# Two loading queues, later layer-1 weights, and idle products at the start of a two-layer adjacency kernel

## The edit

Wq and Wk are loaded whole, two consecutive rows per partition (2 KB pieces) in place of four transfers with 1 KB rows; the same permutation of rows in both leaves the fold the same. Wk and the first pair of x tiles are issued by ScalarE's queue, the others by SyncE's. Layer 1's weights are issued behind half of the mask and x, into a place of their own, and are scaled and cut behind rel of the first half. TensorE makes 12 products of the identity before the fold and 5 behind it, whose results are overwritten. Values 0 wait for high parts alone first, then for the low ones, tile by tile; the passes come in that order.

```diff
+BEFORE_G = 2        # as many pairs as T // 4 was
+WARM = 12
+WARM_ON = 5
...
-            for c in range(C):
-                for w, src in enumerate((wq0, wk0)):
-                    sp.dma_start(w0[:, w, c], wview(src)[:, c]).then_inc(w0_in[c], 16)
+            sp.dma_start(w0[:, 0], eview(wq0)).then_inc(w0_in, 16)
             sp.dma_start(w0[:, 2], wview(wv0)).then_inc(wv0_in, 16)
-            for p in range(PAIRS):
-                ...
-            (w1in and bqc, bkc loaded here)
+            for p in range(1, PAIRS):
+                load_xT(sp, p)
...
                 if h == 0:
                     sp.dma_start(xs[:], xv).then_inc(x_in, 16)
+                    for w, src in enumerate((wq1, wk1, wv1)):
+                        sp.dma_start(w1in[:, w], wview(src)).then_inc(w1_in, 16)
+                    ...
```

TensorE:

```diff
-            pe.wait_ge(consts, 6)
-            for c in range(C):
-                pe.wait_ge(w0_in[c], 16 * 2)
-                for m in range(C):
-                    last = mm(PS[:, SUMS + m, 0:D], w0[:, 0, c, m * P:(m + 1) * P], w0[:, 1, c, :],
-                              start=(c == 0), stop=(c == C - 1))
+            def warm_up():
+                pe.wait_ge(consts, 6)
+                for n in range(WARM):
+                    mm(PS[:, SUMS, 0:P], ident[:], ident[:], start=True, stop=True)
+            def stay_warm():
+                for n in range(WARM_ON):
+                    mm(PS[:, bank(JOBS[0]), 0:P], ident[:], ident[:], start=True, stop=True)
+            def fold_weights():
+                pe.wait_ge(w0_in, 16 * 2)
+                for c in range(C):
+                    for m in range(C):
+                        last = mm(...)
+                last.then_inc(setup_pe, 1)
...
-                    pe.wait_ge(xT_low, C * (p + 1))
                     to = start_job(("v0", p))
                     for i in range(2):
-                        for c in range(C):
-                            t = 2 * p + i
-                            last = three_passes(...)
+                        t = 2 * p + i
+                        for r in range(2):
+                            for c in range(C):
+                                if i == 0:
+                                    pe.wait_ge(xT_low if r else xT_high, C * p + c + 1)
+                                for k in range(2 - r):
+                                    last = mm(to[:, i * D:(i + 1) * D], xT[:, r, c, t * P:(t + 1) * P],
+                                              wv0T[:, k, c, :], start=(r == c == k == 0), stop=(r == 1 and c == C - 1))
...
+            warm_up()
+            fold_weights()
+            stay_warm()
             pe.wait_ge(wv0_low, 1)
-            values0(0)
+            values0(range(BEFORE_G))
             pe.wait_ge(setup_low, 1)
             project_g(0)
-            values0(1)
+            values0(range(BEFORE_G, PAIRS))
```

ScalarE, and VectorE in the same manner (A0 cut behind the first pair of x; layer 1's weights behind rel of the first half):

```diff
+            act.dma_start(w0[:, 1], eview(wk0)).then_inc(w0_in, 16)
+            load_xT(act, 0)
...
             high_xT(0)
-            high_xT(1)
             act.wait_ge(setup_pe, 1)
             act.activation(A0[:, 0], PS[:, SUMS:SUMS + C, 0:D], ACT.Copy).then_inc(setup_high, 1)
-            high_xT(2)
-            high_xT(3)
+            for p in range(1, PAIRS):
+                high_xT(p)
...
-            (w1 high parts cut here)
             high_v0(range(BEFORE_G, PAIRS))
...
                 high_half(G[:, 0, m, :], ("G", 1, m))
+            high_w1()
             negate_mask(0)
```

```diff
             mask_rel(0)
             for m in range(C):
                 low_half(G[:, 1, m, :], G[:, 0, m, :], ("G", 1, m))
+            scale_q()
             norm_out(0)
-            residual(0, range(TH))
+            residual(0, range(2))
+            low_w1()
+            residual(0, range(2, TH))
             mask_rel(1)
```

More of the change, by code:

```diff
@@ L71, in job_list @@
 def job_list():
-    jobs = [("v0", p) for p in range(T // 4)]
+    jobs = [("v0", p) for p in range(BEFORE_G)]
     jobs += [("G", 0, m) for m in range(C)]
-    jobs += [("v0", p) for p in range(T // 4, T // 2)]
+    jobs += [("v0", p) for p in range(BEFORE_G, T // 2)]
     jobs += [("rel", 0, m) for m in range(T)]
@@ L226, in build @@
             [("sq", [P, SQ, HALF], F32)])
-        pt, nr, rel, xT, v0l, k1, G, _, x1Tb = overlay(
+        pt, nr, rel, xT, v0l, k1, G, _, x1Tb, _, w1in = overlay(
             2 * HPG * T * GQ + NRING * N,
@@ L237, in build @@
              ("G", [P, 2, C, HALF], F32R)],
-            [("before_x1Tb", [P, 2 * T * HALF], F32), ("x1Tb", [P, 2, C, HALF], F32R)])
+            [("before_x1Tb", [P, 2 * T * HALF], F32), ("x1Tb", [P, 2, C, HALF], F32R)],
+            [("before_k1", [P, 2 * T * HALF + 2 * C * N + T * D], F32), ("w1in", [P, 3, C, D], F32)])
         stats = sb("stats", [P, T, 6])
@@ L265, in build @@
         rT = k0[:, 1, 0:GQ]
-        w0, w1in = [pt[:, 0, k, 0:6].rearrange("p (w c) d -> p w c d", c=C) for k in range(2)]
+        w0 = pt[:, 0, 0, 0:6].rearrange("p (w c) d -> p w c d", c=C)
         passed = sem("passed")
-        w0_in = [sem(f"w0_in{c}") for c in range(C)]
+        w0_in = sem("w0_in")
         w1_in = sem("w1_in")
@@ L392, in load_first_q, with load_xT @@
                       .then_inc(qs_in[0][j], 16)
+        eview = lambda w: w.rearrange("(p c) d -> p c d", c=C)
+        def load_xT(eng, p):
+            cols = slice(2 * p * P, 2 * (p + 1) * P)
+            eng.dma_start(xTin[:, :, cols], xTv[:, :, cols]).then_inc(xT_in[p], 16)
         @block.sync
         def _(sp):
-            for c in range(C):
-                for w, src in enumerate((wq0, wk0)):
-                    sp.dma_start(w0[:, w, c], wview(src)[:, c]).then_inc(w0_in[c], 16)
+            sp.dma_start(w0[:, 0], eview(wq0)).then_inc(w0_in, 16)
             sp.dma_start(w0[:, 2], wview(wv0)).then_inc(wv0_in, 16)
-            for p in range(PAIRS):
[L402 to L406, removed]
-                for c in range(C):
-                    sp.dma_start(dst[:, c:c + 1], src[c * P:(c + 1) * P].rearrange("(p a) -> p a", a=1)) \
-                      .then_inc(w1_in, 16)
+            for p in range(1, PAIRS):
+                load_xT(sp, p)
             for h in range(2):
@@ L417, in _ @@
                     sp.dma_start(xs[:], xv).then_inc(x_in, 16)
+                    for w, src in enumerate((wq1, wk1, wv1)):
+                        sp.dma_start(w1in[:, w], wview(src)).then_inc(w1_in, 16)
+                    for dst, src in ((bqc, bq1), (bkc, bk1)):
+                        for c in range(C):
+                            sp.dma_start(dst[:, c:c + 1], src[c * P:(c + 1) * P].rearrange("(p a) -> p a", a=1)) \
+                              .then_inc(w1_in, 16)
             sp.dma_start(wo[:], wview(wo1)).then_inc(wo_in, 16)
@@ L581, in three_passes @@
                 return last
-            pe.wait_ge(consts, 6)
-            for c in range(C):
-                pe.wait_ge(w0_in[c], 16 * 2)
-                for m in range(C):
-                    last = mm(PS[:, SUMS + m, 0:D], w0[:, 0, c, m * P:(m + 1) * P], w0[:, 1, c, :],
-                              start=(c == 0), stop=(c == C - 1))
-            last.then_inc(setup_pe, 1)
+            def warm_up():
[9 more added lines that the diff above has]
+                    for m in range(C):
+                        last = mm(PS[:, SUMS + m, 0:D], w0[:, 0, c, m * P:(m + 1) * P], w0[:, 1, c, :],
+                                  start=(c == 0), stop=(c == C - 1))
+                last.then_inc(setup_pe, 1)
             def project_g(h):
@@ L603, in project_g, with values0 @@
                                 last.then_inc(bank_filled, 1)
-            def values0(h):
-                for p in range(h * PAIRS // 2, (h + 1) * PAIRS // 2):
-                    pe.wait_ge(xT_low, C * (p + 1))
+            def values0(pairs):
+                for p in pairs:
                     to = start_job(("v0", p))
                     for i in range(2):
-                        for c in range(C):
-                            t = 2 * p + i
-                            last = three_passes(to[:, i * D:(i + 1) * D],
-                                                lambda r: xT[:, r, c, t * P:(t + 1) * P],
-                                                lambda k: wv0T[:, k, c, :], c == 0, c == C - 1)
+                        t = 2 * p + i
+                        for r in range(2):
+                            for c in range(C):
+                                if i == 0:
[3 more added lines that the diff above has]
+                                              wv0T[:, k, c, :], start=(r == c == k == 0), stop=(r == 1 and c == C - 1))
                     last.then_inc(bank_filled, 1)
+            warm_up()
+            fold_weights()
+            stay_warm()
             pe.wait_ge(wv0_low, 1)
-            values0(0)
+            values0(range(BEFORE_G))
             pe.wait_ge(setup_low, 1)
             project_g(0)
-            values0(1)
+            values0(range(BEFORE_G, PAIRS))
```

(33 more changed lines are left out.)

## The computation

```
# B, N, D, H = 8, 1024, 256, 8; all float32
def layer0(x, adj, Wq, Wk, Wv):
    q, k, v = x @ Wq.T, x @ Wk.T, x @ Wv.T
    rel = adj.T[None] * (q @ k.T)
    rel = rel / norm(rel, axis=2, keepdims=True)
    return rel @ v

def layer1(x, adj, Wq, bq, Wk, bk, Wv, bv, Wo, bo):      # 8 heads of 32
    q, k, v = x @ Wq + bq, x @ Wk + bk, x @ Wv + bv
    scores = q @ k.T / sqrt(32) + (1 - adj) * -1e9
    return (softmax(scores) @ v) @ Wo + bo

x = layernorm(x + layer0(x, adj, ...), eps=1e-5)
x = layernorm(x + layer1(x, adj, ...), eps=1e-5)
```

## The kernel as it stood

| what | value |
|---|---|
| time, median of 3 runs | 234.82 us (233.9 to 235.22) |
| the profiled execution's own time | 233.59 us |
| its span on the slowest core (core 3) | 231.2 us |
| spans of the eight cores | 228.3 to 231.2 us |
| granted clock of the cores | 0.988 to 1.000 |
| busy: PE, DVE, ACT, POOL | 216.8, 173.8, 160.2, 69.5 us |
| chain that ended last, by engine | PE 80%, ACT 6%, DVE 4%, DMA 2%, POOL 2% |
| DMA, 0 to 6, 6 to 12, 12 to 18 us | 133, 248, 299 GB/s |
| DVE, low part of the first two xT tiles | 9.30 to 10.06 us |

### Its profile

The page is one execution under the profiler, slowest core; times in us unless marked ns, Lnnn a source line. Parts: engine busy times, 40 slices in busy tenths (PEclk is TensorE's granted clock), DMA queues, the critical chain, the costliest instruction groups (busy, mean ns, idle before and its releaser), DMA issues.

```text
span 231.2 us, 4729 instructions; the slowest of 8 cores (228.3 to 231.2 us)
## 1 busy us (share of the span) xinstructions
PE 216.8 (94%) x1774; PEld 169.6 (73%) x1774; DVE 173.8 (75%) x320; ACT 160.2 (69%) x283; POOL 69.5 (30%) x89
## 2 busy tenths in 40 slices
PE   1699999999999979989999999999999999999991
PEld 1599889988899868666777777777777767667780
DVE  0368883369653648899899889898998878986864
ACT  2446876059380536799998989989989869976610
POOL 8100592038701640006031031130310410470352
PEclk9999999999999999999999999999999999999997
DMA  5999970000024432871010010010110100010012
GB/s 136 235 299 316 320 148 4 3 0 0 3 52 105 107 91 58 203 173 53 8 48 23 11 43 17 21 51 3 40 30 9 51 14 0 0 48 3 0 48 91
DMA packets 14501, 16.55 MB, mean 72 GB/s; under 512 B 2960, under 2 KB 11152, under 8 KB 14480
## 3 DMA queue, kind: packets, MB, share of 16 engines
q1 hardware_dynamic: 14384, 16.13, 25.9%
q10 hardware_dynamic: 96, 0.13, 0.2%
HBM read 8.39 MB, written 1.05 MB: 41 GB/s over the span
## 4 chain that ended last, share of the span: by engine, by line
PE 80%; ACT 6%; DVE 4%; DMA 2%; POOL 2%; issue 1%; SPq 1%; ACTq 1%; POOLq 0%; DVEq 0%
PE PS L757 25%; PE PS L580 21%; PE PS L771 12%; PE PS L728 12%; PE PS L678 3%; DMA xTin<-in_xT 2%; PE PS L600 2%; PE PS L791 2%; POOL QO L485 2%; ACT nr L984 2%; ACT rel L928 1%; ACT sq L932 1%; ACT x L960 1%; DVE nr L1194 1%; PE PS L639 1%
## 5 line engine op out<-in xcount | busy, mean ns | idle before, releaser
L1194 DVE CUSTOM_DVE_ANT_0 nr<-PS,negmask 128x1024 f32<-128x1024 f32 x64 | 77.7, 1217 | 3.3 <-PE PS L728 1.8
L984 ACT ACTIVATE nr<-nr,least 128x1024 f32<-128x1024 f32 x64 | 73.5, 1149 | 7.2 <-DVE least L1194 6.4
L757 PEld LDWEIGHTS PS<-ident,nr 128*128 128x128 f32 x512 | 56.1, 141 | 21.3 <-issue 12.8
L757 PE MATMUL PS<-ident,nr 128*128 128x128 f32 x512 | 69.4, 278 | 1.4 <-ACT nr L984 0.9
L728 PE MATMUL PS<-KS,QS 128*128 128x512 f32 x128 | 45.1, 433 | 1.2 <-DVE vs L1159 1.2
L1279 DVE COPY pt<-PS 128x512 f32<-128x512 f32 x56 | 38.6, 689 | 9.8 <-PE PS L757 9.5
L1015 ACT ACTIVATE pt<-PS 128x512 f32<-128x512 f32 x64 | 37.9, 593 | 10.8 <-PE PS L757 10.8
L514 POOL TENSOR_TENSOR rrow<-rowsum,minus 128x8 f32<-128x8 f32 (+1 forms) x8 | 12.5, 1561 | 77.6 <-ACT nr L984 77.6
L771 PE MATMUL PS<-pt,vs 128*32 128x256 f32 x448 | 30.2, 385 | 0.0
L580 PE MATMUL PS<-v0h,rel 128*128 128x256 f32 x128 | 23.8, 284 | 0.0
L771 PEld LDWEIGHTS PS<-pt,vs 128*32 128x32 f32 x448 | 11.6, 109 | 15.0 <-issue 10.0
(11 more groups left out here) (102 smaller groups left out, 256.3 us busy)
## 6 DMA issues: line engine op xcount, KB each, us to landing
negmask<-in_adj SPq DMA_DIRECT2D x4, 1024.0 KB, 14.0
KS<-k SPq DMA_DIRECT2D x16, 128.0 KB
QS<-QO SPq DMA_DIRECT2D x48, 32.0 KB, 1.9
KS<-k SPq DMA_DIRECT2D x22, 64.0 KB, 2.0
xTin<-in_xT SPq DMA_DIRECT2D x4, 256.0 KB, 7.0
xs<-in_x SPq DMA_DIRECT2D x1, 1024.0 KB, 16.0
QS<-qlo SPq DMA_DIRECT2D x24, 32.0 KB, 1.9
out<-x SPq DMA_DIRECT2D x3, 256.0 KB, 2.4
```

The source lines that it names most:

```text
L757: last = nc.tensor.transpose(PS[:, turn_bank((half, u)), i * P:(i + 1) * P], nr[:, u % NRING, t * P:(t + 1) * P], ident[:])
L984: act.activation(nr[:, u % NRING], nr[:, u % NRING], ACT.Exp, bias=least[:, u:u + 1], scale=-1.0, accum_out=rowsum[:, u:u + 1]).then_inc(p ...
L1194: v.tensor_tensor_reduce(out=nr[:, u % NRING], in0=PS[:, k:k + 2].rearrange("p k n -> p (k n)"), in1=negmask[:, q0 // P + qi], scale=1.0, ...
```

## On the chip

New time over old: 0.9866, so faster.

The changed kernel takes 231.07 us (median) against 234.44 us for the kernel before in the same comparison: a ratio of 0.9866, 95% interval 0.9835 to 0.9897, that is 3.4 us less by the medians and 3.1 us (2.4 to 3.9) by the ratio. The slowest core's span went from 231.2 to 228.8 us, the profiled execution's own time from 233.59 to 230.99 us.

The account below looks back on a forecast made before the run. The prediction took the kernel as bound by its start: issue of weights and first x pair, two cuts, then gapless TensorE. An earlier start and faster TensorE, 1.5 + 1.7 = 3.2 us, gave 231.6 us, range 229.8 to 233.8 us.

Parts of the forecast that it names:

- Values take 2.97 instead of 4.64 us, 1.7 us from idle products.: First values on TensorE: idle products ahead give back 1.7 us, 24 products taking 2.97 us as later, not 4.64.
- The fold of Wq and Wk gets faster, x is issued sooner, values start 1.5 us earlier.: Kernel start: fold about 2.2 us, ending near 7; x issued 1 to 2 us sooner; values start near 8.7, not 10.21.
- High parts of x used before the low ones exist.: First values: using high parts before low ones exist helps values start near 8.7 us instead of 10.21; no size of its own.
- The late cut of layer 1's weights costs nothing.: Layer 1's weights: their cut, 1.89 us on VectorE, moves to where VectorE and ScalarE have slack, and costs nothing.
- TensorE keeps its gapless order, so the end moves by the same: Behind the first values: TensorE works on without gaps, so the end moves by the same 3.2 us, to 231.6 us.

## Afterwards

### Why the prediction came close, and where it was wrong

The main cause of the gain is TensorE's rate in its first 15 us. Before the change, the 24 products of the first values (x with Wv, for two pairs of tiles) took 4.22 us to the start of G, the job behind them, on average over the cores, and over 4 us on six of eight; after it 3.04 us, and over 4 us on none. Idle products alone (of the identity, with results that are overwritten), put into the kernel before, made it faster by 0.7% (0.9932); taking them out of the changed kernel cost 1.5 us (232.53 against 231.07 us). TensorE on core 5 of the kernel before, and on core 2 of the same kernel with idle products alone:

```profile
9.42 5.12 PE L580 MATMUL PS<-wv0T,xT 128*128 128x256 f32 x24 [0.80 <-DVE xT L1049]
...
11.13 3.04 PE L582 MATMUL PS<-wv0T,xT 128*128 128x256 f32 x24 [1.01 <-DVE xT L1055]
```

The same products in the same order take 5.12 us on the one and 3.04 us on the other, though its x came 1.7 us later, so that no wait for operands explains the difference. On two cores of the kernel before the granted clock itself shows the loss. TensorE in windows on core 6 (busy, passes, granted clock, DMA share, GB/s):

```profile
9.00:10.00 1.00, 0.00 (x0) 1.00 1.02 340
10.00:11.00 1.00, 0.27 (x1) 0.70 1.10 385
11.00:12.00 1.00, 1.00 (x6) 0.50 1.09 370
12.00:13.00 1.00, 1.00 (x7) 0.50 1.08 215
13.00:14.00 1.00, 1.00 (x7) 0.60 0.91 265
14.00:15.00 1.00, 1.00 (x11) 1.00 1.04 369
```

It had done its last pass of the fold at 7.46 us and stood still until 10.73 us; the clock fell to 0.50, the 1.2 GHz level, and the values ran at it until about 13.8 us. In the changed kernel no core shows a granted clock below 1.00 between 8 and 18 us. The 12 idle products ahead of the fold and the 5 behind it were not tried apart. With none of them, the values followed the fold without a standstill on two cores and still took 4.1 us to the start of G, so that filling the stretch behind the fold is not all that counts. The Trainium skill has the two levels in "TensorE: Matmul & The Clock Gate", Part 1: an idle array runs at 1.2 GHz by default and activity releases it to 2.4 GHz; the trace agrees, with 0.50 behind the stretch of standing still.

Point by point, the prediction against the runs:

- **Total.** Forecast 231.6 us (3.2 less), measured 231.07 (3.4 less). The total is near in part by luck. The forecast added 1.5 us of earlier start and 1.7 us of rate; over the eight cores of the profiled executions these measured 0.46 and 1.18 us. With 0.24 us gained between the first and the second group of G, and 0.35 us behind it, that makes the 2.2 us by which the mean span fell. The rest comes from the slowest core, which sets the metric: over 54 executions of the kernel before, a core's span is 230.3 us on average and the slowest core's 232.2 us (median, 230.9 to 234.0); over three of the changed kernel, 228.1 and 228.8 us (228.7 to 229.0). The forecast had no term for this narrower spread, and none for what the loading did to the rate.
- **"Values take 2.97 instead of 4.64 us, 1.7 us from idle products."** The mechanism was right. The size is 1.2 us on average (4.22 to 3.04 us), as two cores had been quick before, for a reason that no run shows.
- **"The fold of Wq and Wk gets faster, x is issued sooner, values start 1.5 us earlier."** This step failed. The fold did shrink from 3.75 to about 1.9 us, but it ended at 8.22 us on average (8.29 before) and not near 7. The forecast priced the 24 passes of the twelve idle products at 0.14 us each, from a late stretch of the kernel; at the start they took 0.19 to 0.23 us each and kept TensorE until 5.9 to 6.8 us instead of 5. The first pair of x, issued 1.75 us sooner, was cut at 8.35 us instead of 8.42, so an earlier issue did not bring it sooner. What held it up is not shown: on the slowest cores 135 GB/s came in the first 6 us against 133 before, but on average over the cores 160 against 137, so that more bytes did come early, if not those of x. The Trainium skill has this in "DMA: Bandwidth & Descriptors", "Issuing engines are not separate DMA queues": transfers of all issuing engines share the same 16 DMA engines, and a second issuer saves only the issue. The trace agrees in that the earlier issue left x's cut where it was. Values start 0.46 us sooner on average (9.36 against 9.82); on the slowest core they start at 9.92 and end at 13.38 us, where the forecast had 8.7 and 11.7. Where x comes early, the idle products hold the values up themselves: on core 1 x was cut from 6.63 us on, and the values started at 9.31, behind the fold and the last idle product. As these are not the slowest cores, it cost nothing.
- **High parts of x used before the low ones exist.** Taken as part of that start, it brings the first product forward by 0.8 us (from 1.36 to 0.56 us behind the first high cut where x is late), but TensorE then waits for low parts within the values. With the old order put back the changed kernel took 231.37 us: 0.3 us, within the noise of the ratios.
- **A way that was missed.** The prediction gave the loading credit for an earlier x. Alone in the kernel before it brought 0.6% (0.9941) with x no earlier: the fold waits for whole weights, starts 0.8 us later (5.06 against 4.28) and ends 0.5 us later, TensorE stands still for 1.0 instead of 1.5 us ahead of the values, and these take 3.67 instead of 4.22 us. That the shorter standstill is the reason is not shown, as single cores contradict it (0.80 us still and 5.12 us for the products on one, 1.4 and 3.04 us on another). Idle products do the same job better, and with them in place the old loading costs nothing (0.9862). The parts are therefore not added: 0.7% and 0.6% alone, and 1.2% for the changed kernel with the old passes, which has both and the late weights.
- **"The late cut of layer 1's weights costs nothing."** It held: alone it measured 1.0002. The forecast did not see the wait that it removes. In the kernel before, core 2 waited 2.3 us for the last bias and TensorE stood still for 1.08 us ahead of rel. What its removal is worth once the start is fast stays open: with the early weights the changed kernel measured 0.9872 (0.9829 to 0.9915). The new order in which A0 and x are cut was never tried alone.
- **Where the gain lands.** "TensorE keeps its gapless order, so the end moves by the same" held: the span less the start of the second group of G is the same within 1.4 us over all cores and kernels profiled, and its mean fell by 0.35 us (199.29 to 198.94) with the change.

### What to carry to other kernels

Where TensorE waits for its first operands and then sets the end, give it idle products for the whole wait, behind the first real work as well as ahead of it (here both were tried together only), and end them before the operands come. Judge it on every core, since the slowest counts, by the time of a fixed group of products. An earlier issue on a second queue need not bring the first operand sooner, even where more bytes come; look for an earlier use of what has landed, and subtract the waits that come back right behind it.

### What the runs showed that was not expected

The column of the granted clock does not show every slow start. On core 2 of the kernel before it reads 1.00 throughout, also before TensorE's first instruction, while 24 products take 4.65 us. One pass of them is recorded with 0.415 us (median), and with 0.280 us on core 7, where they took 3.04. In the changed kernel the 24 idle passes of 128 columns take 4.47 to 5.49 us, 0.19 to 0.23 us each, and the ten behind the fold 1.11 us, 0.11 us each, all at a column of 1.00. The duration of a known group of products is the better witness.

Removing a wait ahead of TensorE's first work can be worth less than it looks: the fold began 2 us later in the changed kernel (6.26 against 4.28 us) and ended at the same time. And the same program took between 2.88 and 4.96 us for the first 24 products of values on the eight cores of one execution before, so that a small change at the start is judged from many cores, not from one.
